# GpSimd takes over the addition of xn to x and the folds, xmid leaves in halves, and VectorE casts the ternary units

### What does this kernel compute?

```python
h = layernorm(x)
Q, K, V = h @ W_q.T, h @ W_k.T, h @ W_v.T
S = (Q K^T within chunks of 32 tokens) * decay_mask      # decay = sigmoid(log_decay[0])
a = (sigmoid(h @ W_g.T) * (S V)) @ W_o.T + h
x = x + a
h = layernorm(x)
def ternary(w):                                          # over the whole of W1, of W2
    return clip(round(w / max(mean(abs(w)), 1e-8)), -1, 1)
h1 = gelu(h @ ternary(W1).T + b1)                        # 1024 -> 4096, gelu with erf
x = x + h1 @ ternary(W2).T + b2                          # 4096 -> 1024
```

### What does the change do?

GpSimd adds `xns` to `xf` (eight slices of 512 elements a partition) and makes both folds (seven slices each) for subtiles 0 to 13 of the loop; its first fold of subtile i+1 waits for VectorE's four `vsums` of subtile i. VectorE keeps these works for the last two subtiles. The store of `xmid` is split into two halves of four feature rows. ScalarE only rounds the units; VectorE subtracts the rounding constant and clips from above (float32 to bf16) and then from below, in two instructions. The units are shifted by one place: two at the start of a subtile, one after the second and one after the fifth `qs`.

```diff
--- before.py
+++ after.py
@@ -41,7 +41,7 @@
 def tern_unit(i, k):
 
 
-    u = 4 * (i - THETA_SUB - 1) - 1 + k
+    u = 4 * (i - THETA_SUB - 1) - 2 + k
     return u if 0 <= u < NUNIT else None
 
 
...
@@ -362,17 +361,23 @@
                     if u is not None and u + 2 < NUNIT:
                         load_unit(NUNIT + u + 2)
 
+                def store_half(h):
+                    dst = bass.AP(xmid, i * SUB + 4 * h * 128 * T, [[T, 128], [128 * T, 4], [1, SUB]])
+                    e.dma_start(dst, xmo[:, 4 * h:4 * h + 4, :]).then_inc(s_xm, 16)
+
                 for k in range(7):
                     next_abs(k)
-                for k in range(3):
+                for k in range(4):
                     next_tern(k)
                 for c in range(4):
                     e.wait_ge(s_res, 8 * i + 2 * c + 2)
+                    if c == 3:
+                        store_half(1)
                     if i + 2 < nsub:
                         load_x(i + 2, c)
-                e.dma_start(cols(xmid, i), xmo[:]).then_inc(s_xm, 16)
+                    if c == 1:
+                        store_half(0)
                 next_abs(7)
-                next_tern(3)
 
             def free(u):
                 v, r = divmod(u, 16)
@@ -407,14 +412,53 @@
                 e.dma_start(wkn[:, 2 * c:2 * c + 2, :], bass.AP(wk_n, 2 * c * 128 * D, src)).then_inc(s_wqk[c], 16)
             for nm, dst, src in (("wg", wgs, wg_t), ("wo", wos, wo_t)):
                 e.dma_start(dst[:], bass.AP(src, 0, [[D, 128], [128 * D, DC], [1, D]])).then_inc(s_w[nm], 16)
-            for u in range(NUNIT):
+            def store_unit(u):
+                if u is None:
+                    return
                 if u == NUNIT - 1:
-                    e.wait_ge(s_cast, NUNIT)
-                    e.wait_ge(s_xm, 16 * 2)
+                    e.wait_ge(s_clip, NUNIT)
+                    e.wait_ge(s_xm, 32 * 2)
                     for t in (0, 1):
                         e.dma_start(xb[:, :, t * SUB:(t + 1) * SUB], cols(xmid, t)).then_inc(s_fx0[t], 16)
                 e.wait_ge(s_tern, u + 1)
                 e.dma_start(unit_out(u), wt[u % 2][:]).then_inc(s_wst[u % 2], 16)
+
+            def xadd(i, c0, c1):
+                e.wait_ge(s_xn, i + 1)
+                for c in range(c0, c1):
+                    e.tensor_tensor(xf[i % 2][:, c, :], xf[i % 2][:, c, :], xns[i % 2][:, c, :],
+                                    ALU.add).then_inc(s_xadd, 1)
+
+            def fold(j, k):
+                n = 6 * (2 * (j - 1) + k)
+                if k == 0:
+                    e.wait_ge(s_x[j % 2], 64 * ((j + 1) // 2))
+                    e.wait_ge(s_xn, j)
+                    e.wait_ge(s_stat, 2 * j)
+                else:
+                    e.wait_ge(s_sq, 2 * j)
+                    e.wait_ge(s_fold, 2 * j - 1)
+                src = (xf[j % 2], sq)[k]
+                for c in range(4):
+                    e.tensor_tensor(f4[:, c, :], src[:, c, :], src[:, 4 + c, :], ALU.add).then_inc(s_f4, 1)
+                for c in (0, 1):
+                    e.wait_ge(s_f4, n + 3 + c)
+                    e.tensor_tensor(f4[:, c, :], f4[:, c, :], f4[:, 2 + c, :], ALU.add).then_inc(s_f4, 1)
+                e.wait_ge(s_f4, n + 6)
+                e.tensor_tensor(foldb[k][:], f4[:, 0, :], f4[:, 1, :], ALU.add).then_inc(s_fold, 1)
+
+            for i in range(nsub - 1):
+                store_unit(tern_unit(i, 0))
+                store_unit(tern_unit(i, 1))
+                if i < nsub - 2:
+                    xadd(i, 0, 4)
+                    if i >= 1:
+                        e.wait_ge(s_vs, 4 * i)
+                    fold(i + 1, 0)
+                    fold(i + 1, 1)
+                    xadd(i, 4, 8)
+                store_unit(tern_unit(i, 2))
+                store_unit(tern_unit(i, 3))
 
             def load_x(j):
                 e.wait_ge(s_fcen, 8 * j)
...
@@ -891,14 +935,6 @@
                 e.activation(stg[k % 2][:], stg[k % 2][:], AF.Identity, bias=rcol[:],
                              scale=inv[:, w:w + 1]).then_inc(s_rnd, 1)
 
-            def cast_unit(u):
-                k = NUNIT + u
-                e.wait_ge(s_rnd, u + 1)
-                if u >= 2:
-                    e.wait_ge(s_wst[u % 2], 16 * (u // 2))
-                e.activation(wt[u % 2][:, 0:4 * BL], stg[k % 2][:], AF.Identity, bias=nrcol[:],
-                             scale=1.0).then_inc(s_cast, 1)
-
             def vcopy(which, i, r):
                 n = 2 * (i - 1) + r
                 if which == "1":
...
@@ -957,11 +992,9 @@
                 for do in range(DC):
                     e.wait_ge(s_p, 8 * i + do + 1)
                     e.copy(qs[:, do, :], pb[do % 4][:]).then_inc(s_pe, 1)
-                    if do == 0 and tp is not None:
-                        cast_unit(tp)
                     if do == 1:
                         absolute(0)
-                    if do in ((1, 2) if last2 else (4, 6)) and i >= 1 and i + 1 < nsub:
+                    if do in ((1, 2) if last2 else (4, 5)) and i >= 1 and i + 1 < nsub:
                         square1(i + 1, 0 if do in (1, 4) else 1)
                 if i >= 1:
                     vcopy("1", i, 0)
@@ -973,9 +1006,8 @@
                     vcopy("21", i, 0)
                     absolute(1)
                     absolute(2)
-                    if tq is not None:
-                        round_unit(tq)
-                        cast_unit(tq)
+                    if tc is not None:
+                        round_unit(tc)
                     if last2:
                         fsquares(0, 0)
                     vcopy("21", i, 1)
@@ -987,24 +1019,20 @@
                         square1(1, 1)
                     if do in (1, 3, 5):
                         absolute(3 + do // 2)
-                    if do == 1 and tr is not None:
-                        round_unit(tr)
-                    if do == 3 and tr is not None:
-                        cast_unit(tr)
-                    if do == 5 and ts is not None:
-                        round_unit(ts)
+                    if do == 2 and td is not None:
+                        round_unit(td)
                     if do == FST_DO and last2:
                         means(0, 0)
                         fsquares(0, 1)
                 if i + 1 < nsub:
                     mean_sq(i + 1)
                     absolute(6)
-                    if ts is not None:
-                        cast_unit(ts)
+                    if ta is not None:
+                        round_unit(ta)
                     rstd1(i + 1)
                     absolute(7)
-                    if tn is not None:
-                        round_unit(tn)
+                    if tb is not None:
+                        round_unit(tb)
                 if last2:
                     means(0, 1)
                     rows_rstd(0)
...
@@ -1172,7 +1200,7 @@
                 e.wait_ge(s_rstd, j + 1)
                 if j >= 2:
                     e.wait_ge(s_g, 8 * (j - 1))
-                    e.wait_ge(s_xadd, j - 1)
+                    e.wait_ge(s_xadd, 8 * (j - 1))
                 e.tensor_tensor(xns[j % 2][:], xc[:], rows(rows_r, DC), ALU.mult).then_inc(s_xn, 1)
 
             def fold_a(j, t, k, c):
@@ -1270,8 +1298,12 @@
             def ternary(u):
                 w = wt[u % 2]
 
-                e.wait_ge(s_cast, u + 1)
-                e.tensor_scalar(w[:, 0:4 * BL], w[:, 0:4 * BL], 1.0, -1.0, ALU.min, ALU.max).then_inc(s_t1, 1)
+                e.wait_ge(s_rnd, u + 1)
+                if u >= 2:
+                    e.wait_ge(s_wst[u % 2], 16 * (u // 2))
+                e.tensor_scalar(w[:, 0:4 * BL], stg[u % 2][:], ROUND, 1.0, ALU.subtract, ALU.min).then_inc(s_clip, 1)
+                e.wait_ge(s_clip, u + 1)
+                e.tensor_scalar(w[:, 0:4 * BL], w[:, 0:4 * BL], -1.0, None, ALU.max).then_inc(s_t1, 1)
                 e.wait_ge(s_t1, u + 1)
                 b11, b21, b22, b12, t1, t2, t3 = (w[:, q * BL:(q + 1) * BL] for q in range(7))
                 e.tensor_tensor(t1, b12, b11, ALU.subtract).then_inc(s_t2, 1)
@@ -1288,7 +1320,7 @@
                 n = 4 * (i - 1)
                 if S == 3:
                     e.wait_ge(s_xn, i + 1)
-                    e.wait_ge(s_xm, 16 * i)
+                    e.wait_ge(s_xm, 32 * i)
                 elif S == 2:
                     e.wait_ge(s_vs, n + 2)
                 elif S == 4:
...
@@ -1378,13 +1409,13 @@
                 xfb = xf[i % 2]
                 last2 = i == nsub - 2
                 last = i == nsub - 1
-                mid = 1 <= i < nsub - 2
-                tp, tq, tr, tl = tern_unit(i, 0), tern_unit(i, 1), tern_unit(i, 2), tern_unit(i - 1, 3)
+                ta, tb, tc, td = (tern_unit(i, k) for k in range(4))
                 e.wait_ge(s_xn, i + 1)
-                e.tensor_tensor(xfb[:], xfb[:], xns[i % 2][:], ALU.add).then_inc(s_xadd, 1)
+                if i >= nsub - 2:
```

(46 more changed lines are left out.)

### Where does the old version spend its time?

One profiled execution on the slowest core, in us unless ns is written; L12 is line 12 of the kernel. 1 busy time (PEld: TensorE's weight loads), 2 busy tenths in 40 slices (PEclk: granted clock), 3 DMA queues, 4 the chain that ended last, 5 costly groups with the idle time before them and its releaser, 6 DMA issues.

```text
span 2559.4 us, 41710 instructions; the slowest of 8 cores (2554.1 to 2559.4 us)
## 1 busy us (share of the span) xinstructions
PE 2516.9 (98%) x12209; PEld 1160.0 (45%) x12388; DVE 1719.3 (67%) x2420; ACT 1318.6 (52%) x1848; POOL 81.9 (3%) x122
## 2 busy tenths in 40 slices
PE   8999999999999999999999999999999999999999
PEld 3444444444444444444444444444444444444444
DVE  2766668777778776757757757657657667667544
ACT  3466656566666344463563553553553643653542
POOL 1000000000000000000000000000000000000000
PEclk9999999999999999999999999999999999999999
DMA  9655636556666213226325325334334434423322
GB/s 180 184 181 192 205 121 168 145 158 161 159 163 154 73 53 104 82 86 187 89 87 169 107 81 156 115 92 140 121 95 142 127 96 125 143 88 118 121 92 95
DMA packets 108873, 330.01 MB, mean 129 GB/s; under 512 B 8690, under 2 KB 25586, under 8 KB 100466
## 3 DMA queue, kind: packets, MB, share of 16 engines
q1 hardware_dynamic: 81426, 236.11, 30.2%
q0 software_dynamic: 27232, 91.23, 14.0%
HBM read 272.78 MB, written 65.01 MB: 132 GB/s over the span
## 4 chain that ended last, share of the span: by engine, by line
PE 92%; DVE 3%; DMA 2%; issue 2%; ACT 0%; DVEq 0%; SPq 0%; ACTq 0%
PE pb L742 30%; PE pv L711 13%; PE psm L711 9%; PE stsq L711 9%; PE pb L667 8%; PE pb L634 7%; PE pb L599 6%; PE pv L581 3%; DMA xmid<-xmo 2%; PE pb L581 1%; PE pv L615 1%; PE pv L654 1%; PE stsq L581 1%; DMA xf<-x_t 1%; PE pb L482 1%
## 5 line engine op out<-in xcount | busy, mean ns | idle before, releaser
L742 PE MATMUL pb<-hop,wur 128*128 128x512 bf16 x3496 | 779.7, 379 | 4.3
L742 PEld LDWEIGHTS pb<-hop,wur 128*128 128x128 fp8e4 x3576 | 349.7, 98 | 423.0 <-issue 6.5
L711 PE MATMUL pv<-xop,wur 128*128 128x512 f16 x1536 | 386.2, 379 | 1.7 <-DVE t L1526 0.5
L711 PE MATMUL psm<-xop,wur 128*128 128x512 f16 x1024 | 262.6, 379 | 0.2 <-ACT h L1038 0.2
L711 PE MATMUL stsq<-xop,wur 128*128 128x512 f16 x1024 | 262.8, 379 | 0.0
L634 PE MATMUL pb<-xns,wgs 128*128 128x512 bf16 x1007 | 238.2, 379 | 0.9
L711 PEld LDWEIGHTS pv<-xop,wur 128*128 128x128 fp8e4 x1536 | 146.3, 97 | 189.7 <-issue 21.5
L667 PE MATMUL pb<-qs,wos 128*128 128x512 bf16 x992 | 221.1, 379 | 5.5 <-DVE qs L1438 2.7
L599 PE MATMUL pb<-xns,wa 128*128 128x512 bf16 x1008 | 223.0, 379 | 0.8
L1549 DVE TENSOR_TENSOR hop<-hop,h 128x512 bf16<-128x512 bf16 x128 | 54.4, 425 | 220.4 <-ACT h L1038 220.4
L1587 DVE TENSOR_TENSOR acc<-pb,acc 128x512 f32<-128x512 f32 x223 | 152.8, 688 | 46.3 <-PE pb L742 42.1
(11 more groups left out here) (200 smaller groups left out, 3176.0 us busy)
## 6 DMA issues: line engine op xcount, KB each, us to landing
wur<-wq SPq DMA_DIRECT2D x256, 448.0 KB, 4.4
stg<-wu_t SPq DMA_DIRECT2D x64, 1024.0 KB, 7.0
xf<-x_t SPq DMA_DIRECT2D x64, 512.0 KB, 4.6
out_t<-acc POOLq DMA_DIRECT2D x31, 1024.0 KB, 7.9
xmid<-xmo SPq DMA_DIRECT2D x16, 1024.0 KB, 10.1
xr<-xmid POOLq DMA_DIRECT2D x32, 512.0 KB, 6.9
wq<-wt POOLq DMA_DIRECT2D x32, 448.0 KB, 6.4
xb<-xmid POOLq DMA_DIRECT2D x7, 2048.0 KB, 22.3
```

Of the source, the lines that this page charges most:

```text
L711: mm = e.matmul(bank[:], w[:, OP[P], kc, :], xop[:, OP[P], kc, :], start=(P in (1, 2, 5) and kc == 0), stop=(kc == 3), skip_group_check=True)
L742: mm = e.matmul(bank[:], wur[unit_2(q, k // 4) % RING][:, OP[P], k % 4, :], hop[:, k, OP[P], :], start=(P in (1, 2, 5) and k == 0), stop=( ...
```

### How fast was the old version?

| what | before |
|---|---|
| time, median of 3 runs | 2560.9 us (2559.28 to 3034.76) |
| the profiled execution: time, span of its slowest core | 2560.96 us, 2559.4 us |
| TensorE matmul busy | 2516.9 us (98%) |
| VectorE busy | 1719.3 us (67%) |
| ScalarE busy | 1318.6 us (52%) |
| GpSimd busy | 81.9 us (3%) |
| chain that ended last | TensorE 92%, VectorE 3%, DMA 2%, issue 2% |
| one subtile of the attention half, 694.40 to 754.10 us | 59.70 us: TensorE 57.59, VectorE 45.84, ScalarE 36.63 |
| granted TensorE clock, all cores | 0.998 to 1.000 of full speed |

### What did the forecast say?

The prediction took TensorE, nearly always busy in the attention half, as the bound: 2560.9 - 6 + 10 = 2565 us, set at 2563 us for small gains from earlier sums and free ScalarE time, range 2549 to 2588 us.

### What happened to the run time?

Run time went up by 0.79%.

The changed kernel takes 1.0079 times the time of the kernel before (95% interval 1.0061 to 1.0096), about 20 us more than 2560.4 us: slower, clear of the measurement, and within 2%. The profiled execution took 2578.36 us against 2560.96 us, 17.4 us more.

A forecast was written before the change was run, and what follows sets the result against it.

The forecast's parts named there:

- nothing but TensorE's waits could change the time: Attention half: TensorE has a matmul in flight nearly all the time, so only its few waits can be won.
- GpSimd's folds would come in time for their matmul: 14 fold slices on GpSimd, from about 711.2 us, needed by `stats1` at 735.3 us: 1.7 us a slice, no wait expected.
- the cast would cost about 1.3 us and put a wait of that size behind the unit after the fifth `qs`, 10 us in 8 subtiles: VectorE's float32 clip, 2048 elements, ahead of three needed `qs`: all 1.3 us a new wait in each four-unit subtile, 10 us.
- this is the only new wait: Attention half: the sum adds only the clip's 10 us behind the fifth `qs`; GpSimd hold-ups were left to the slower case.
- the case of an 8 us unit and a 2617 us kernel: GpSimd and VectorE block each other: ternary units 8 not 4 us, `stats1` waits, 7 us in 8 subtiles; slower side 0.06.
- 6.1 us of waits for ScalarE's copy would be won: Value products' waits for ScalarE's copy, held up through VectorE's 2.29 us fold; moving the fold off VectorE wins all 6.1 us.
- a sum of -6 and +10: Waits for ScalarE's copy won, 6 us, against new waits behind the float32 clip, 10 us: 2560.9 to 2565 us, set at 2563.

### Why was the prediction right in its range and short in its sum?

The main cause of the slowdown is that VectorE's cast and clip of the ternary units, 1.22 us from float32, stands inside VectorE's stream of gate products `qs`, for which TensorE waits. Waits for `qs` rose from 1.9 to 19.8 us on core 0 from 345 to 820 us, the stretch of the ternary units. With the casts put back on ScalarE and the rest of the change kept, they were 1.9 us again and the kernel took 1.0015 times the time before, with an interval of 0.999 to 1.0041; with the units alone changed it took 1.0062 times. The whole change took 1.0079 times.

- That nothing but TensorE's waits could change the time: right. TensorE was busy 2516.9 us before and 2516.2 us after. VectorE's busy time fell by 109 us while the kernel became slower.
- That GpSimd's folds would come in time for their matmul: right. A slice took 1.15 to 1.27 us against the 1.7 us that were free. In the subtile read the fold ended 6.7 us before its matmul. The Trainium skill, GPSIMD Engine Reference, section 3.1, led to 1.1 us as an estimate, from 4497 ns for four times as many elements; the trace has a little more, and the trace decides.
- That the cast would cost about 1.3 us and put a wait of that size behind the unit after the fifth `qs`, 10 us in 8 subtiles: right. The instruction took 1.22 us, the whole unit became 1.33 us longer (2.60 to 3.94 us undisturbed), the wait went from 0.24 to 1.57 us, and it makes 10.7 us.
- That this is the only new wait: here the sum failed. I had taken the unit after the second `qs` as safe and had kept hold-ups between GpSimd and VectorE for the case of an 8 us unit and a 2617 us kernel. In fact a mild hold-up was enough, which took the unit to 5.5 us. Two of the unit's instructions took 1.46 and 1.19 us in place of 0.69 and 0.43 us, 1.5 us together. This came on top of the 1.33 us that the cast adds and used up the slack behind that unit (about 1.9 us, an estimate from these lengths and the wait), and 1.01 us showed. With GpSimd's last four additions moved behind the late units, the two instructions were back at 0.69 and 0.42 us, the waits fell by 7.2 us, and the kernel took 2572.1 us. It takes both parts. With the casts back on ScalarE, one core still had the unit stretched by 1.5 us in five of eight subtiles, and no wait followed; with the longer unit and without GpSimd's work no wait followed either.
- That 6.1 us of waits for ScalarE's copy would be won: mis-sized, and its cause was read in part only. On the core that the page shows the wait fell to 1.4 us, so 4.7 us were won. Six of the eight cores of the kernel before had only 1.1 to 1.4 us of it, and two of these six had nearly the same span (2558.2 and 2559.1 us against 2559.4 us) with longer waits in the set-up. As the metric is the slowest core, a gain on one core does not count in full. With the casts back on ScalarE and the rest of the change kept, the nine undisturbed runs were not faster than the kernel before but 1.5 us slower at the median.

The 2.29 us fold stands on every core, so it can't alone have made this wait long on one. VectorE's sums first wait for the store of `xmid` to land, and on that core they did so longer. The same subtile of the kernel before, two lines of core 0 and then two of core 2:

```profile
706.17 1.29 DVE L1299 TENSOR_TENSOR vop<-xns 128x1024 bf16<-128x1024 bf16 x2 [2.01 <-DMA xmid<-xmo]
...
713.17 1.02 PE L581 MATMUL stsq<-wvs,vop 128*128 128x512 bf16 x4 [0.20 <-ACT v L913]
```

```profile
708.40 1.29 DVE L1299 TENSOR_TENSOR vop<-xns 128x1024 bf16<-128x1024 bf16 x2 [3.36 <-DMA xmid<-xmo]
...
715.40 1.02 PE L581 MATMUL stsq<-wvs,vop 128*128 128x512 bf16 x4 [1.55 <-ACT v L913]
```

VectorE waited 1.35 us longer for the store, and TensorE 1.35 us longer for the copy. This is read from one subtile; no run changed the store alone. With the units alone changed, whose longer instructions also make the sums late, TensorE waited for the copy on every core, 5.7 us from 345 to 820 us.

So 2563 us was a sum of -6 and +10. What came was nearly 0, +10.7 and +7.2. The time stayed inside the range, 2549 to 2588 us, because the range was wide enough for the term that was left out, and that is luck as far as this term goes.

The hold-up has the form that the Trainium skill, SBUF — State Buffer, section "Who interferes with whom", describes: a VectorE instruction with two inputs in SBUF, or a cast or `tensor_scalar` in a 2-port mode, contends with a GpSimd instruction that reads SBUF for the port pair the two share, and whichever comes second is blocked. The trace agrees as far as it goes. The stretched instructions are of these kinds; in the subtile read each ran 0.77 us over, and GpSimd's additions in that subtile took up to 2.14 us where the shortest took 1.15 us. The two `vop` sums that run beside the first four additions went from 0.69 to 1.48 and 1.46 us as well, and TensorE waited at most 0.2 us for them. That the port is the reason is argued from this, not isolated; that running side by side is the reason is shown by the kernel with the additions moved.

### What carries over to other kernels?

An engine with a third of its time idle can still be the one to wait for: before work is moved to it, look at what TensorE takes from it next, and how much slack stands just there, unit by unit. A slack that holds 1.3 us more work need not hold it and a hold-up of 1.5 us together; two changes that cost nothing alone in a place may cost something together. And a wait to be won has to be looked for on every core, not only on the one that the page shows.

### What did the runs show of the hardware?

- GpSimd's addition of 128x512 float32 took 1.27 us in the folds (VectorE: 2.29 us for four times as much, 0.57 us each), 1.15 us with bf16 inputs; `xf` and `xns` mixed took 1.31 us in the mean, 1.16 us at the median and up to 2.14 us beside VectorE.
- Beside these, a VectorE clip of 128x2048 bf16 took up to 1.46 us in place of 0.69 us, a difference of 128x512 bf16 1.19 in place of 0.43 us and a sum of 128x1024 bf16 1.48, at the median, in place of 0.69 us: 0.76 to 0.79 us over, though their own lengths differ. The float32 cast in the same train of additions mostly took 1.28 to 1.30 in place of 1.22 us, but 2.15 us in one of the seven subtiles, so how much an instruction is held up changes with where it falls in the train.
- VectorE's `tensor_scalar` from float32 in SBUF to bf16, 2048 elements, took 1.22 us, 0.6 ns an element, where its subtraction of a PSUM row from float32 `xf` took 4.41 us for 4096 elements, 1.08 ns each.
